# First self-attention of a Perceiver block: where the causal mask is added to the scores

## What was changed

The mask matmul goes, with its two bf16 constants and the semaphore that announced them. VectorE adds the float32 mask to the scores, reading PSUM and writing the SBUF tile `pa`; the maxima and the exponentials then read `pa`, the latter in place.

```diff
-        ident_b = sb("ident_b", [P, P], BF16)
-        causal_b = sb("causal_b", [P, P], BF16)
-        masks_ready = sem("masks_ready")
+        a_masked = sem("a_masked")
...
             def l0_attn():
-                pe.wait_ge(masks_ready, 1)
...
-                            pe.matmul(bank[6 + u], ident_b[:], causal_b[:].unsqueeze(1).broadcast_to([P, TT, P]),
-                                      start=True, stop=False, skip_group_check=True)
                             for t in range(TT):
                                 mm = pe.matmul(bank[6 + u][:, t * P:(t + 1) * P], qaT[:, u, t * P:(t + 1) * P],
-                                               kaT[:, u, t * P:(t + 1) * P], start=False, stop=True, skip_group_check=True)
+                                               kaT[:, u, t * P:(t + 1) * P], start=True, stop=True)
                             mm.then_inc(a_scored, 1)
...
                             for t in range(TT):
-                                e = act.activation(pa[:, u, t, :], bank[6 + u][:, t * P:(t + 1) * P], ACT.Exp, bias=maxa[:, u, t:t + 1],
+                                e = act.activation(pa[:, u, t, :], pa[:, u, t, :], ACT.Exp, bias=maxa[:, u, t:t + 1],
                                                    scale=HDA ** -0.5, accum_out=suma[:, u, t:t + 1])
...
-                v.tensor_copy(ident_b[:], ident)
-                v.tensor_copy(causal_b[:], const("causal")).then_inc(masks_ready, 1)
...
                             v.wait_ge(a_scored, 2 * n + u + 1)
-                            chain(v.tensor_reduce(maxa[:, u, :], bank[6 + u].rearrange("p (t k) -> p t k", t=TT), AX.X, ALU.max))
+                            v.tensor_tensor(pa[:, u, :, :], bank[6 + u].rearrange("p (t k) -> p t k", t=TT),
+                                            const("causal").unsqueeze(1).broadcast_to([P, TT, P]), ALU.add).then_inc(a_masked, 1)
+                            v.wait_ge(a_masked, 2 * n + u + 1)
+                            chain(v.tensor_reduce(maxa[:, u, :], pa[:, u, :, :], AX.X, ALU.max))
```

## What the kernel has to compute

```python
k = jnp.einsum('ihd,bpd->biph', W_K, x)
q = jnp.einsum('ihd,bpd->biph', W_Q, x)
v = jnp.einsum('ihd,bpd->biph', W_V, x)
scores = jnp.einsum('biph,biqh->biqp', k, q)
mask = jnp.tril(jnp.ones((pos, pos), dtype=x.dtype))
masked = scores * mask - jnp.float32(10000000000.0) * (1.0 - mask)
attn = jax.nn.softmax(masked / jnp.sqrt(jnp.float32(d_head)), axis=-1)
z = jnp.einsum('biqp,biph->biqh', attn, v)
z_flat = jnp.transpose(z, (0, 2, 1, 3)).reshape(b, pos, -1)
out = jnp.einsum('df,bqf->bqd', W_O, z_flat)
```

## Baseline

| | |
|---|---|
| median of 3 runs | 954.07 us (952.79 to 956.1) |
| profiled execution | 954.37 us, its span 952.3 us |
| busy share of the span | TensorE 93%, VectorE 42%, ScalarE 47%, GpSimd 4% |
| granted TensorE clock, mean | 0.971 |
| mask matmuls of this stage (L803) | 16 of 379 ns, 169.9 to 303.9 us |
| score matmuls (L806) | 128 of 275 ns |
| ScalarE, 128x512 from SBUF (L1309) / from PSUM (L1314) | 630 ns / 595 ns |

### Profiler output for the unedited kernel

How to read it: one execution, slowest core, us unless ns; L and a number is a source line. 1 busy time by engine, 2 the same in 40 slices (tenths; PEclk the granted TensorE clock), 3 DMA queues, 4 the chain that set the end, 5 groups by cost and what they waited for, 6 DMA issues and landing times.

```text
span 952.3 us, 27864 instructions
## 1 busy us (share of the span) xinstructions
PE 888.9 (93%) x11560; PEld 597.4 (63%) x11560; DVE 396.7 (42%) x875; ACT 445.6 (47%) x826; POOL 34.5 (4%) x56
## 2 busy tenths in 40 slices
PE   6899996999999799999999999999999996779997
PEld 4788884677677545566556565666666664565554
DVE  4677774454445533323232332323232322545444
ACT  2777772232223133665556655566556564431110
POOL 0111110000000000000000000000000000300000
PEclk9999997999999799999999999999999998779999
DMA  4333341111225000323342334334343314001221
GB/s 129 62 62 62 62 95 54 45 44 44 79 82 175 1 0 1 74 40 74 69 81 44 70 69 74 74 49 72 62 80 67 59 19 108 1 1 53 80 66 39
DMA packets 57289, 57.75 MB, mean 61 GB/s; under 512 B 13300, under 2 KB 53236, under 8 KB 56052
## 3 DMA queue, kind: packets, MB, share of 16 engines
q1 hardware_dynamic: 57204, 56.47, 26.4%
HBM read 41.94 MB, written 0.52 MB: 45 GB/s over the span
## 4 chain that ended last, share of the span: by engine, by line
PE 80%; ACT 5%; DMA 5%; DVE 5%; issue 3%; SPq 2%; DVEq 1%
PE banks L1022 10%; PE banks L963 8%; PE banks L990 7%; PE banks L858 6%; PE banks L1037 6%; PE banks L795 6%; DMA qaT<-r_heads 4%; ACT wa L1408 3%; PE banks L841 3%; PE banks L865 3%; PE banks L812 3%; PE banks L904 2%; PE banks L747 2%; PE banks L689 2%; PE banks L698 2%
## 5 line engine op out<-in xcount | busy, mean ns | idle before, releaser
L1408 ACT ACTIVATE wa<-banks 128x1024 f32<-128x1024 f32 x192 | 186.1, 1021 | 129.2 <-PE banks L1022 129.2
L1022 PE MATMUL banks<-q1bd,k1n 32*128 32x256 f32 (+1 forms) x1664 | 118.7, 399 | 10.6 <-DVE k1n L1793 5.4
L990 PE MATMUL banks<-w,big 128*32 128x256 f32 x1664 | 109.3, 381 | 0.0
L963 PE MATMUL banks<-big,w 128*32 128x384 f32 (+1 forms) x1024 | 102.5, 518 | 0.0
L1037 PE MATMUL banks<-wa,big 128*32 128x128 f32 x3072 | 101.5, 273 | 0.0
L1037 PEld LDWEIGHTS banks<-wa,big 128*32 128x32 f32 x3072 | 87.5, 110 | 15.3 <-issue 1.0
L1022 PEld LDWEIGHTS banks<-q1bd,k1n 32*128 32x128 f32 (+1 forms) x1664 | 73.9, 180 | 35.0 <-ACT wa L1408 12.9
L990 PEld LDWEIGHTS banks<-w,big 128*32 128x32 f32 x1664 | 50.0, 110 | 58.3 <-issue 37.6
L1798 DVE COPY big<-banks 128x256 f32<-128x256 f32 x100 | 42.4, 424 | 100.3 <-PE banks L990 99.4
L858 PE MATMUL banks<-xnT,ffn_w 128*128 128x512 f32 x136 | 62.6, 614 | 0.0
L795 PE MATMUL banks<-xnT,wa 128*128 128x512 f32 x128 | 58.0, 607 | 0.8 <-ACT xnT L1270 0.8
(11 more groups left out here) (282 smaller groups left out, 1259.3 us busy)
## 6 DMA issues: line engine op xcount, KB each, us to landing
big<-in_ctxT SPq DMA_DIRECT2D x24, 384.0 KB, 4.5
qaT<-r_heads SPq DMA_DIRECT2D x96, 96.0 KB, 3.2
wa<-in_wa SPq DMA_DIRECT2D x8, 1024.0 KB, 4.8
ffn_w<-in_gu SPq DMA_DIRECT2D x17, 256.0 KB, 2.7
big<-in_ctxT SPq DMA_DIRECT2D x8, 512.0 KB, 4.7
qaT<-r_heads SPq DMA_DIRECT2D x28, 128.0 KB, 4.0
ctx_k<-in_ctxT SPq DMA_DIRECT2D x27, 128.0 KB, 2.0
ctx_v<-in_ctxT SPq DMA_DIRECT2D x26, 128.0 KB, 2.0
```

Source lines behind the costliest of these rows:

```text
L963: mm = pe.matmul(key_bank(n, m)[own, 0:w], w1[:, 1, c, m * P + q * QR:m * P + (q + 1) * QR], ctxc[j][:, :, c, :], start=(c == 0), stop=(c ...
L990: mm = pe.matmul(value_bank(b, t)[own], ctxc[j][:, t - CHUNK[j], c, own], w1[:, 2, c, :], start=(c == 0), stop=(c == DC - 1), skip_group_c ...
L1022: mm = pe.matmul(bank[4 + q][0:keys, m * 256:(m + 1) * 256], k1n[j % 2][own, m, o:o + keys], q1bd[u][own, m, :, :].rearrange("p h q -> p ( ...
L1408: act.activation(p1_half(t, m)[0:keys, :], pair[2 + m][0:keys, :], ACT.Exp, scale=HD1 ** -0.5).then_inc(p1_ready, 1)
```

## Forecast, written ahead of the run

The prediction took TensorE to be the limit, waiting at the transposes for a softmax without slack. A delay of 0.8 us a pass gives 6.5 us in eight, slower exponentials up to 1 us more: 960.8 us, range 957.3 to 963.3.

## On the chip

Change in run time: +0.68%.

The change made the kernel slower: 959.93 us (median of 7 runs, 956.37 to 960.33) against 952.79 us for the kernel before (median of 7, 950.87 to 956.1), a ratio of 1.0068 with a 95% interval of 1.0052 to 1.0084. The spans of the profiled executions are 957.7 and 952.3 us.

A forecast was written before the change was run, and what follows sets the result against it.

The forecast's parts named there:

- what the mask matmul is worth to TensorE: Score block: removing the mask matmul saves TensorE 0.44 us a pass, 3.5 us in all, with scores 0.22 us earlier.
- the delay of the second head's exponentials: Softmax: second head's maxima ready at 231.25 instead of 230.17, so its exponentials begin 0.8 us later.
- no slack left: Softmax between scores and transposes: transposes already wait 3.6 us in 16 times, so whatever lengthens it is paid by TensorE.
- The bound of 3.5 us for the gain in all: Mask matmuls over the whole stage: their removal gains 3.5 us, and only if nothing else is waited for.
- the second transposes: End of each pass: already waiting 0.28 us, they start 0.8 us later; eight passes give 6.5 us.
- The 0.2 us set down for hand-overs on VectorE: VectorE's softmax work for both heads: some 0.2 us of hand-overs on top of 3.10 us of operations.
- the terms that it added up (6.5 us): Eight passes, each with the second transpose 0.8 us later, give 6.5 us.
- up to 1 us in all: Exponentials reading SBUF may be a few tens of ns longer each, up to 1 us more in all.

## Review

### Why the prediction was right

The forecast was 960.8 us, 6.7 us over the kernel before, with a range of 957.3 to 963.3; the measured 959.93 us lies inside it. The mechanism, a softmax without slack that VectorE's addition lengthens, held. Two steps were off: what the mask matmul is worth to TensorE (0.21 us a pass and not 0.44), and how the delay of the second head's exponentials comes about.

**Main cause.** Moving the causal mask from TensorE to VectorE lengthens the softmax chain between the scores and the transposes, for which TensorE already waited. With the mask matmul kept and VectorE's addition put beside it, a pass over two heads takes 19.89 us against 18.97 us; the addition and the SBUF path thus cost 0.92 us. With the mask matmul taken away and nothing put in its place a pass takes 18.77 us; the removal brings 0.20 us. Together that is 0.71 us a pass, as the change itself showed (19.68 us), and 5.7 us in eight passes. Of the 0.91 us by which the pass of the changed kernel exceeds the one without any mask, 0.77 us is the addition (19.54 us with addition, maxima and exponentials all in PSUM, against 18.77 us) and 0.14 us the SBUF path.

**Slack, then full price.** One addition a head puts 1.44 us of work on VectorE in a pass (two of 0.72 us from start to start), and 0.77 us of it reached the pass. With the addition made twice for each head, another 1.44 us, a pass took 21.11 us, 1.43 us more than in the changed kernel. The difference is slack that the kernel before still had for the second head: VectorE stood idle 0.21 us ahead of its reduction, and its maxima were ready (230.16 us) 0.32 us before ScalarE took them (230.48 us). So "no slack left" held at the transposes, but not for the second head's maxima.

**What the mask matmul was worth.** The prediction said that the removal saves TensorE 0.44 us a pass and that this only lengthens its wait, save for 0.22 us by which the scores are ready earlier. The pass became shorter by 0.20 us with VectorE as before and by 0.21 us with the addition, so the net came out; the step did not hold. TensorE never had the 0.44 us: its score block shrank from 2.22 to 2.01 us, because the second head's scores then wait for VectorE's copy of that head's queries, a wait that the second mask matmul had hidden: without it the two steps between matmuls at that place are 0.26 and 0.18 us in place of 0.11. The waits at the transposes did not grow by the removal: with VectorE as before the second is 0.27 us against 0.28, with the addition 0.42 us either way. Whether a full 0.44 us would have reached the pass no run here shows. The bound of 3.5 us for the gain in all was by the same reading twice too high: eight passes could win 1.7 us.

**How much later the softmax gets.** The prediction added up addition, reduction and small multiply for both heads, and put the second head's exponentials and the second transposes 0.8 us later. The transposes came 0.78 us later, but that agreement is in part luck: the parts of the sum were off and made up for each other. The 0.2 us set down for hand-overs on VectorE were not there: from the first addition to the second head's maxima took 3.13 us (211.31 to 214.44) against 3.10 us of work, since the next head's addition starts before the multiply has ended (212.83 against 212.92). So the second head's exponentials began only 0.67 us later (4.30 us after the start of the block against 3.63). The rest came from the second head's exponentials themselves, each of which took longer from start to start.

Nor was it the second head's maxima alone that set the 0.67 us. ScalarE runs all eight exponentials of the changed kernel without a break, and its first began 0.51 us later (2.75 us after the start of the block against 2.24), by one addition of 0.72 us less the 0.21 us by which the scores were earlier; four slower exponentials make the other 0.16 us. The two paths, two additions to the second head's maxima or one addition and slower exponentials, end within 0.07 us of each other here. With the exponentials in PSUM ScalarE waits for the maxima, 0.49 us from one exponential to the next in place of 0.34, and with a second addition it idles 0.59 us for them. Of the 0.78 us at the transposes 0.71 us is left in the pass; why 0.07 us comes back behind them stays open.

**The exponentials from SBUF.** The prediction kept these out of the terms that it added up (6.5 us) and allowed up to 1 us in all. With addition, maxima and exponentials left in PSUM, a pass took 19.54 us instead of 19.68, so the SBUF path costs 0.14 us a pass, 1.1 us in eight; the rest of the eight slower steps hides behind the wait for the second head's maxima, which the PSUM kernel has and the changed one has not. The groups of instructions of this stage, by form (busy us, mean ns), show it beside the step from one exponential to the next, which went from 0.345 us (229.09 to 231.51 us in seven steps) to 0.387 us (212.96 to 215.67 us), first before, then after:

```profile
L1343 ACT ACTIVATE pa<-banks,maxa 128x128 f32<-128x128 f32 x64 | 22.5, 377 | 11.5 <-DVE maxa L1755 11.5
```

```profile
L1338 ACT ACTIVATE pa<-pa,maxa 128x128 f32<-128x128 f32 x64 | 24.8, 387 | 15.6 <-DVE maxa L1751 15.6
...
L1750 DVE TENSOR_REDUCE maxa<-pa 128x4 f32<-128x512 f32 x16 | 11.0, 686 | 0.6
```

The mean of one instruction rises by only 10 ns; its cost in the stream, the step, by 42 ns. The Trainium skill, "Perfetto Trace Analysis", section "Optimizing Scalar/DVE Operations", puts ScalarE's access overhead at about 93 ns for SBUF and 51 ns for PSUM; the difference, 42 ns, agrees with the 42 ns measured here. The same section puts VectorE's at about 60 ns for SBUF and 125 ns for PSUM. No such saving shows here: the reduction took 686 ns from SBUF and 691 ns from PSUM in the run that kept everything there, and the next operation followed it after 0.72 us in both.

**Which transposes wait.** The prediction spoke of the second transposes. Those do set the pass, since the weight load still waits there after the values matmuls, but the first wait grew more: 1.03 us against 0.17, the second 0.42 us against 0.28. The first head's chain is longer by its own addition, and the values matmuls between the two transposes then hide part of the second head's delay. A reader who looks for the longest wait alone would put the whole cost on the first head.

**What is left.** The passes give 5.7 us, the medians differ by 7.1 us (6.5 us by the ratio), and the difference is not settled. In the profiled executions the first pass cost another 0.7 us: from its first projection to that of the second pass it took 22.3 us (161.5 to 183.8) against 20.9 us (161.3 to 182.2), 0.71 us of which is the change. The granted clock goes with the rest in these two traces: between 164 and 166 us it was 0.84 before and 0.50 after, and the sixteen projections that ran there took 8.77 us before and 9.49 us after. A further 1.0 us lay in the experts (48.3 us against 47.3), and about 2 us were given back later, so that the spans differ by 5.4 us. Such differences appear in the other kernels in either direction, and are single executions.

### What to carry to other kernels

TensorE's 93% busy share did not mean that work taken off it would pay. Each round here had a short wait for another engine (0.28 us), and whatever lengthened that engine's chain beyond its slack was paid: 0.77 us for the first addition a head, 1.43 us for the second. Before moving work off the busiest engine, add up the chain that it moves onto, head by head, with the slack at each hand-over. An operation that seems free on an engine 42% busy costs its full length, once for each head that queues there, when it stands between a product and the matmul that needs it and no slack is left.

Count also what the removed work was hiding. The step from the mask matmul to the next matmul was 0.22 us, but the second of the two in a pass had covered a wait for a copy, and taking both away gave TensorE 0.21 us and not 0.44.

### What the runs showed of the hardware that was not expected

ScalarE's 128x128 exponentials with their sums follow each other by 0.387 us when they read SBUF and by 0.345 us when they read PSUM, though the listed mean of one differs by 10 ns. The read-out of the sums, listed between them, has a mean that moves the other way (216 ns beside PSUM, 186 ns beside SBUF); the step, not the duration, tells the cost.

When TensorE's granted clock comes back after a wait between stages moves the time by about 1 us in these traces (the experts took 48.4 us against 47.3). Without any mask 1.5 us were won up to the router, and only 0.4 us of it was left when the experts had ended (372.5 against 372.9 us).
